# A graph layer on one core: the split of b2 and the first node loads move to later places in the opening

## The chip, the cores and the metric

The kernel runs on one core of a Trainium2 chip. The metric is the device time of one execution in microseconds (us); lower is better. The core has five engines with their own instruction streams, which run in their written order and wait for one another by semaphores: PE (matrix products), DVE (vector), ACT (scalar functions), POOL (GpSimd) and SP (which only issues transfers). ACT and POOL issue transfers too.

## The reference

```
h   = relu(layernorm(x))                         # x: 100000 nodes x 128, fp32
msg = relu(h[src] + edge_attr)                   # 25000 edges, sorted by dst
agg = segment_sum(msg, dst)
y   = relu(((1 + eps) * h + agg) @ W1 + b1) @ W2 + b2
out = x + y
```

## The kernel before

**Blocks, pairs and groups.** The nodes are cut into 196 blocks of 512. The matrix work is done block by block; two blocks are a pair (pair p is blocks 2p and 2p+1), and one load of x (`load_x`, 512 KB) or one store of the output serves a pair. The edges are cut into 49 groups of 512.

**The node side.** DVE takes the statistics of a block (`node_stats`, L656, two instructions), ACT the square root for four blocks at once (`deviations`, or `early_nodes` at L1032 for the first twelve blocks), DVE makes scale and offset of it (L664 to L666 for the first twelve, else L796 to L806), and ACT writes the normalised h_t (`normalise`, L998, four instructions a block). PE transposes h_t into ps_h and adds the messages of the block with two selection matrices (`transpose_and_sum`, L1138 and L1146); ACT copies it out (hT, L1011); PE multiplies by W1 (`up`, L1153); ACT adds b1 (uT, L1016); PE multiplies by W2 (`down`, L1165); DVE adds x (`add`, o_t, L845); ACT issues the store (L978).

**The edge side.** POOL gathers x of the sources of a group (L528, four gathers a group), DVE takes their statistics (L675), ACT the root, DVE the offsets (L806), POOL writes z_t (`normalise_edges`, L545, in two halves at two steps), DVE adds the edge attributes (`edge_sum`, L693), SP stores the messages to memory (L432), and when they have landed SP loads three windows of messages for each of two pairs (`load_messages`, L420, v_t). For each pair POOL then makes `rel` (L586), ACT m_hi (L1006), DVE the selection matrices `sel` (L827) and m_lo (L817), and only then can PE do the sums of the pair's blocks. Group 3's messages are the first that pair 4 needs; pairs 2 and 3 need the store of group 2.

**The bias b2.** For half of the blocks PE adds b2 with one more matmul (L1161), of rows `b2_rows`. DVE splits b2 into three bf16 parts (`split_b2`, L754 to L762, seven instructions), ACT spreads the result over the rows (`spread_b2`, L1050). PE waits for it (`s_der`) ahead of `down` of block 1.

**What sets the order.** Each engine runs `step(i, c)` over steps 0, 1, 2, ... (24 of them, then a loop over rounds, then a tail). A step does each stage for the block that lies a fixed lag behind: statistics of block t at DVE's step t, h_t of block t - 5, PE's sums at place t - 8, and so on. In the opening the first twelve blocks have an order by hand: the products of blocks 0 to 3 are done at places -4 to -1, blocks 4 to 7 at 0 to 3, blocks 8 to 11 at 6 to 9 (`block_at`), `NORMED_AT` says at which step of ACT which h_t is written, and their statistics are taken by `early_nodes`. Their x is loaded by SP: blocks 8 to 11 by two `load_x` in `group(0, 1)`, which stand behind the message loads of pairs 0 and 1 and ahead of the store of group 2. Blocks 12 to 23 are loaded by ACT in its steps 4, 6, ... 14. From step 16 on ACT loads blocks t + 8 and t + 9 in every even step t. Instructions behind a waiting one on the same engine wait too.

Of the kernel before, what the change touches and what calls it, by code (L numbers as in the profile page):

```python
# [41 lines left out]
X_EARLY = 12  # L42
EARLY = 12

U = 24
# [41 lines left out]
def gnn_layer(nc, x, pairs, dst_flat, indices, edge_attr, w1, b1, w2, b2, eps, out):  # L87
# [21 lines left out]
    with ctx:  # L109
# [182 lines left out]
        def block_at(place):  # L292

            return place + 4 if place < 4 else place + 2 if 6 <= place < 10 else None

        def run_product(stage, i, c, lag):

            i, c = i + (c - lag) // U, (c - lag) % U
            if isinstance(i, int) and -4 <= i * U + c < (8 if lag == STORE_LAG else 12):
                n = block_at(i * U + c)  # L300
                if n is not None and not (lag == STORE_LAG and n >= 8):
                    stage(0, n)
            elif not isinstance(i, int) or 0 <= i * U + c < N_BLOCKS:
                stage(i, c)
# [46 lines left out]
        def no(i, c):  # L351

            return i * U + c
# [16 lines left out]
        def load_x(eng, i, c):  # L370
            if isinstance(i, int) and no(i, c) == LAST - 1:
                for b, first in ((0, no(i, c) * BLOCK), (1, LAST_BASE)):
                    eng.dma_start(x_t[:, c + b, :, :], x[first:first + BLOCK, :].rearrange("(p j) f -> p j f", j=TILES)
                                  ).then_inc(x_loaded[c // 2], 16)
            else:
                eng.dma_start(x_t[:, c:c + 2, :, :].rearrange("p b j f -> p b (j f)"),
                              x[bass.ds(no(i, c) * BLOCK, 2 * BLOCK), :].rearrange("(b p j) f -> p b (j f)", b=2, j=TILES)
                              ).then_inc(x_loaded[c // 2], 16)
# [3 lines left out]
        def _(sp):  # L382
# [31 lines left out]
            def load_messages(p, slot):  # L414

                at_least(sp, lo_ready, p - V_SLOTS + 1)
                sp.load(start_regs, starts[0:1, bass.ds(p * WINS, WINS)])
                for w in range(WINS):
                    s = sp.snap(start_regs[w], min_val=0, max_val=EDGES - WIN_EDGES)
                    sp.dma_start(v_t[:, slot, w, :], msgs[bass.ds(s, WIN_EDGES), :]).then_inc(v_loaded[slot], 16)  # L420

            def group(i, q):

                g = i * UB + q
                known = isinstance(i, int)
                z = z_t[:, q % Z_SLOTS, :, :].rearrange("p j f -> p (j f)")
                sp.wait_ge(v_ready, g + 1)
                if known and g == N_GROUPS - 1:
                    sp.dma_start(msgs[g * GROUP:EDGES, :].rearrange("(p j) f -> p (j f)", j=TILES), z[0:LAST_ROWS, :]
                                 ).then_inc(v_stored, 16)  # L430
                else:
                    sp.dma_start(msgs[bass.ds(g * GROUP, GROUP), :].rearrange("(p j) f -> p (j f)", j=TILES), z  # L432
                                 ).then_inc(v_stored, 16)
                if not known or g + EA_SLOTS < N_GROUPS:
                    load_attr(g + EA_SLOTS, q % EA_SLOTS)
                if not known or g + UB < N_GROUPS:
                    sp.dma_start(ind_t[:, q, :, :].rearrange("p s j -> p (s j)"), indices[bass.ds((g + UB) * 128, 128), :]
                                 ).then_inc(ind_loaded[q], 16)
                if known and g == 0:
                    return  # L440
                sp.wait_ge(v_stored, 16 * g + 16)
                for b in range( 4 if known and g == N_GROUPS - 1 else 2):
                    load_messages(2 * g - 2 + b, (2 * q - 2 + b) % V_SLOTS)
                if known and g == 1:
                    load_x(sp, 0, 8)
                    load_x(sp, 0, 10)

# [191 lines left out]
        def _(dve):  # L639
# [91 lines left out]
            def early_nodes(blocks):  # L731
                for c in blocks:
                    last = node_stats(0, c)
                    if c % BATCH == BATCH - 1:
                        last.then_inc(s_early, 1)
# [112 lines left out]
            def step(i, c):  # L848
                if isinstance(i, int) and i * U + c == 0:
                    select(0, 1)  # L850
                    edge_low(0, 1)
                    early_sum(2)
                    select(0, 3)
                    edge_low(0, 3)
                    early_nodes((8, 9, 10, 11))
                if isinstance(i, int) and i * U + c == 3:
                    split_b2()
                if isinstance(i, int) and i * U + c == 5:
                    early_scales(2)
                run(rows_stats, i, c)  # L860
                run_product(add, i, c, ADD_LAG)
                batch_ended = c % BATCH == 0
                if batch_ended:
                    run(reciprocals, i, c, 1)
                run_product(add_b2, i, c, B2_LAG)
                selected = isinstance(i, int) and i * U + c < 5
                if (c - SELECT_LAG) % 2 == 1 and not selected:
                    run_product(select, i, c, SELECT_LAG)
                if batch_ended:
                    run(node_factor, i, c, 1)  # L870
                if (c - LOW_LAG) % 2 == 1 and not selected:
                    run_product(edge_low, i, c, LOW_LAG)
                if batch_ended:
                    run(offsets, i, c, 1)
                if (c - SUM_LAG) % BATCH == 0:
                    run_edges(edge_sum, i, c, SUM_LAG)
# [88 lines left out]
        def _(act):  # L965
# [15 lines left out]
            def deviations(i, c):  # L981
                k = c // BATCH
                act.wait_ge(stats_ready, i * (U // BATCH) + k + 1)
                rows = rows_of(i, c)
                sd, squares = std[:, k, rows], stats[:, k, rows, 2]
                sc.activation(sd, squares, ACT.Sqrt, bias=lneps[:], scale=1.0 / D).then_inc(std_ready, 1)
# [43 lines left out]
            def early_nodes(k):  # L1030
                act.wait_ge(s_early, k + 1)
                sc.activation(std[:, k, 0:NN], stats[:, k, 0:NN, 2], ACT.Sqrt,  # L1032
                              bias=lneps[:], scale=1.0 / D).then_inc(early_std, 1)
# [13 lines left out]
            def spread_b2():  # L1047
                act.wait_ge(s_prm, 64)
                act.wait_ge(s_b2, 1)
                sc.activation(b2_rows[:, :, :], b2_mix[:, :].unsqueeze(1).broadcast_to([128, TILES, D]),  # L1050
                              ACT.Copy).then_inc(s_der, 1)

            NORMED_AT = {0: 5, 1: 6, 5: 7, 8: 8, 9: 9, 10: 10, 11: 11}

            def step(i, c):
                if isinstance(i, int) and i == 0 and c % 2 == 0 and 4 <= c < U - X_EARLY + 4:
                    load_x(act, 0, X_EARLY + c - 4)
                if isinstance(i, int) and i * U + c == 6:
                    spread_b2()
                opening = isinstance(i, int) and i * U + c < EARLY + NORM_LAG  # L1060
                if opening and c in (0, 1):
                    edge_high(0, 2 * c + 1)
                if (c - STORE_LAG) % 2 == 0:
                    run_product(store, i, c, STORE_LAG)

                    if not (isinstance(i, int) and i * U + c < STORE_LAG):
                        run(lambda i, c: load_x(act, i, c), i, c, STORE_LAG - U)
                run_product(copy_h, i, c, COPY_LAG)
                if opening and c in NORMED_AT:
                    normalise(0, NORMED_AT[c])  # L1070
                if not opening:
                    run(normalise, i, c, NORM_LAG)
                if c % BATCH == BATCH - 1 and not (opening and c < 8):
                    run(deviations, i, c)
                run_product(bias_relu, i, c, RELU_LAG)
                if opening and c == 6:
                    early_nodes(2)
                if opening and c == 7:
                    deviations(0, 3)
                    edge_high(0, 5)  # L1080
                if opening and c == 8:
                    edge_high(0, 7)
                    deviations(0, 7)
                if (c - HIGH_LAG) % 2 == 1 and not (opening and c < 8):
                    run_product(edge_high, i, c, HIGH_LAG)
# [150 lines left out]
```

## Time and profile before

| | us |
|---|---|
| median of 3 runs | 612.27 (611.81 to 612.95) |
| the profiled execution | 614.37 |
| its span, first to last instruction | 612.7 |
| PE busy | 569.0 (93%) |
| ACT busy | 566.1 (92%) |
| DVE busy | 553.8 (90%) |

The transfers moved 162.22 MB, 265 GB/s in the mean. A row of the timeline gives start, duration, engine, line, operation, output and inputs, the count where equal instructions are merged, and in brackets the idle time before it and what ended that. Digits are left out of names there: `b_rows` is b2_rows, `b_mix` is b2_mix, `ps_o` any of its buffers. Times of the timeline are from the start of the span.

### The profile page before, as it was taken

The numbers are of one execution on the slowest core, as the hardware profiler recorded it, in microseconds if no ns is written. First come the engines' busy times: TensorE is split into PE (matmuls) and PEld (weight loads), VectorE is DVE, ScalarE is ACT, GpSimd is POOL, SyncE is SP. The second block draws the span as 40 slices with busy tenths as digits, with TensorE's granted clock in tenths as the row PEclk, the third lists the DMA queues.
The fourth block names the chain that finished last, engine by engine and source line by source line (L and its number), as shares of the span: only waits on it lengthen the run. The fifth ranks groups of instructions, "written<-read, shape, count | busy, mean of one in ns | idle before, by whom it ended". The sixth has DMA issues, their size and how long they took to land.

```text
span 612.7 us, 15671 instructions
## 1 busy us (share of the span) xinstructions
PE 569.0 (93%) x3631; PEld 458.0 (75%) x3631; DVE 553.8 (90%) x1423; ACT 566.1 (92%) x1332; POOL 334.8 (55%) x571
## 2 busy tenths in 40 slices
PE   1068889999999999999999999999999999999997
PEld 0046667788788887887888878878878888788785
DVE  7667899999999999999999999999999999998874
ACT  1757599999999999999999999999999999999993
POOL 7766785655655655655565656656656556521100
PEclk9979899999999999999999999999999999999999
DMA  5684989989988989999889989889899899886424
GB/s 158 209 263 115 320 265 295 321 279 300 292 275 288 313 263 293 303 279 294 290 271 304 297 270 293 299 271 317 277 272 319 276 278 316 263 258 205 132 105 151
DMA packets 123885, 162.22 MB, mean 265 GB/s; under 512 B 19987, under 2 KB 58128, under 8 KB 123852
## 3 DMA queue, kind: packets, MB, share of 16 engines
q10 hardware_dynamic: 53122, 99.67, 48.9%
q1 hardware_dynamic: 64458, 49.32, 26.9%
q0 software_dynamic: 6272, 12.86, 6.8%
q8 instruction: 12, 0.20, 0.1%
q14 instruction: 21, 0.17, 0.1%
HBM read 97.39 MB, written 64.40 MB: 264 GB/s over the span
## 4 chain that ended last, share of the span: by engine, by line
PE 85%; DMA 4%; POOL 3%; DVE 2%; issue 2%; ACT 1%; SPq 1%; ACTq 0%; POOLq 0%; DVEq 0%
PE ps_u L1153 27%; PE ps_o L1165 27%; PE ps_h L1146 15%; PE ps_h L1138 13%; PE ps_o L1161 3%; POOL xs_t L528 2%; DMA msgs<-z_t 1%; DMA xs_t<-in_x,ind_t 1%; DMA x_t<-in_x 1%; POOL z_t L545 1%; DMA ind_t<-in_indices 1%; SPq L420 0%; ACT hT L1011 0%; DVE sel L827 0%; DVE stats L656 0%
## 5 line engine op out<-in xcount | busy, mean ns | idle before, releaser
L998 ACT ACTIVATE h_t<-x_t,nbias,rstd 128x128 f32<-128x128 f32 x784 | 390.1, 835 | 2.8 <-DVE nbias L666 1.5
L1165 PEld LDWEIGHTS ps_o<-w_sb,uT 128*128 128x128 f32 x1568 | 205.5, 192 | 81.5 <-issue 68.1
L528 POOL DMA_INDIRECT xs_t<-in_x,ind_t x196 | 200.8, 1025 | 52.1 <-issue 48.4
L1153 PE MATMUL ps_u<-hT,w_sb 128*128 128x512 f32 x392 | 209.5, 616 | 9.3 <-ACT hT L1011 8.8
L1165 PE MATMUL ps_o<-w_sb,uT 128*128 128x128 f32 x1568 | 206.4, 275 | 0.2 <-ACT uT L1016 0.2
L1016 ACT ACTIVATE uT<-ps_u,b_sb 128x512 f32<-128x512 f32 x196 | 201.0, 1025 | 3.4 <-PE ps_u L1153 3.4
L1011 ACT ACTIVATE hT<-ps_h 128x512 f32<-128x512 f32 x196 | 183.5, 936 | 5.2 <-PE ps_h L1146 3.9
L845 DVE TENSOR_TENSOR o_t<-ps_o,x_t 128x512 f32<-128x512 f32 x196 | 133.6, 682 | 37.0 <-PE ps_o L1165 35.0
L656 DVE BATCH_NORM_STATS2 stats<-x_t 128x6 f32<-128x256 f32 x392 | 147.4, 418 | 0.4 <-DMA x_t<-in_x 0.4
L1138 PE MATMUL ps_h<-ident,h_t 128*128 128x128 f32 x784 | 119.1, 275 | 15.4 <-ACT h_t L998 15.4
L1146 PE MATMUL ps_h<-sel,m_hi 128*128 128x344 f32 (+1 forms) x392 | 126.0, 335 | 6.4 <-DVE m_lo L817 6.4
L545 POOL TENSOR_SCALAR z_t<-xs_t,rstd,nbias 128x128 f32<-128x128 f32 x184 | 84.1, 463 | 87.4 <-DVE nbias L806 85.9
L1146 PE MATMUL ps_h<-sel,m_lo 128*128 128x344 f32 (+1 forms) x392 | 109.7, 300 | 0.0
L1138 PEld LDWEIGHTS ps_h<-ident,h_t 128*128 128x128 f32 x784 | 93.5, 143 | 20.0 <-ACT h_t L998 15.8
L827 DVE TENSOR_SCALAR sel<-offs,rel 128x344 fp32r<-128x344 f32 (+1 forms) x294 | 99.2, 393 | 4.0 <-POOL rel L586 4.0
L1006 ACT ACTIVATE m_hi<-v_t 128x384 fp32r<-128x384 f32 x98 | 84.7, 865 | 2.5 <-DMA v_t<-msgs 2.5
L586 POOL TENSOR_TENSOR rel<-v_t,base 128x3 f32<-128x3 f32 x97 | 29.4, 303 | 100.9 <-DMA v_t<-msgs 87.7
L1146 PEld LDWEIGHTS ps_h<-sel,m_hi 128*128 128x128 f32 x392 | 75.5, 193 | 7.0 <-DVE sel L827 7.0
L1146 PEld LDWEIGHTS ps_h<-sel,m_lo 128*128 128x128 f32 x392 | 76.0, 194 | 0.0
L1153 PEld LDWEIGHTS ps_u<-hT,w_sb 128*128 128x128 f32 x392 | 63.9, 192 | 11.6 <-ACT hT L1011 9.6
L835 DVE TENSOR_TENSOR x_t<-x_t,b_sb 128x512 f32<-128x512 f32 x104 | 70.7, 680 | 0.0
L817 DVE SCALAR_TENSOR_TENSOR m_lo<-v_t,m_hi 128x384 fp32r<-128x384 f32 x98 | 54.0, 551 | 0.0
(82 smaller groups left out, 227.1 us busy)
## 6 DMA issues: line engine op xcount, KB each, us to landing
out<-o_t ACTq DMA_DIRECT2D x97, 512.0 KB, 3.5
x_t<-in_x ACTq DMA_DIRECT2D x91, 512.0 KB, 5.9
v_t<-msgs SPq DMA_DIRECT2D x294, 66.0 KB, 2.4
msgs<-z_t SPq DMA_DIRECT2D x48, 264.0 KB
ea_t<-in_edge_attr SPq DMA_DIRECT2D x48, 256.0 KB, 5.9
xs_t<-in_x,ind_t POOLq DMA_INDIRECT x196, 3.7
x_t<-in_x SPq DMA_DIRECT2D x6, 512.0 KB, 4.9
ind_t<-in_indices SPq DMA_DIRECT2D x43, 4.0 KB, 5.5
```

Source lines behind the costliest of these rows:

```text
L528: pool.indirect_dma_start(out=xs_t[:, slot, j, :], out_offset=None, in_=x, in_offset=bass.IndirectOffsetOnAxis(ap=ind_t[:, slot, 0, j:j + ...
L545: last = nc.gpsimd.tensor_scalar(z[:, j, 0:D], xs[:, j, :], scale[:, j:j + 1], shift[:, j:j + 1], ALU.mult, ALU.add)
L656: last = ve.bn_stats(stats[:, k, o + j:o + j + 2, :].rearrange("p a b -> p (a b)"), x_t[:, c, j:j + 2, :].rearrange("p j f -> p f j"))
L827: last = ve.tensor_scalar(sel[:, s, w, :, 0:n], offs[:, :, 0:n], rel[:, p, w:w + 1], None, ALU.is_equal)
L845: ve.tensor_tensor(o_t[:, s, :, :].rearrange("p j f -> p (j f)"), ps_o[c % 4][:], x_t[:, c, :, :].rearrange("p j f -> p (j f)"), ALU.add). ...
L998: last = sc.activation(h_t[:, c % H_SLOTS, j, :], x_t[:, c, j, :], ACT.Relu, bias=nbias[:, k, o + j:o + j + 1], scale=rstd[:, k, o + j:o + ...
L1011: sc.activation(hT[:, c % 4, :], ps_h[c % 2][:], ACT.Copy).then_inc(hT_ready, 1)
L1016: sc.activation(uT[:, c % 4, :], ps_u[c % 2][:], ACT.Relu, bias=b1_sb[:]).then_inc(uT_ready, 1)
L1138: te.matmul(ps[:, 128 * j:128 * j + 128], h_t[:, c % H_SLOTS, j, :], ident[:], is_transpose=True, start=(j == 0), stop=False, skip_group_c ...
L1146: last = te.matmul(o, part[:, s, w, :], sel[:, s, w, :, first - CUTS[w]:end - CUTS[w]], start=False, stop=(w == pieces[-1][0] and part is ...
L1153: te.matmul(ps_u[c % 2][:], w1_sb[:], hT[:, c % 4, :], start=True, stop=True).then_inc(psu_ready, 1)
L1165: last = te.matmul(ps[:, 128 * j:128 * j + 128], uT[:, c % 4, 128 * j:128 * j + 128], w2_sb[:], start=(j == 0 and not b2_by_pe(i, c)), sto ...
```

## The change

Five edits, all in the opening. SP loads blocks 8 to 11 behind the message loads of pairs 2 and 3 (in `group(0, 2)`), no longer behind those of pairs 0 and 1. DVE splits b2 directly behind m_lo of pair 1. DVE takes the statistics of blocks 8 and 9 in step 6 and of 10 and 11 in step 8, and their scales in step 9. ACT spreads b2 in step 7 behind uT of block 1, takes the root of blocks 8 to 11 in step 9, and writes their h_t at steps 10 to 13. ACT loads blocks 12 to 23 in its steps 8, 10, ... 18.

```diff
@@ SP, group(i, q)
-                if known and g == 1:
+                if known and g == 2:
                     load_x(sp, 0, 8)
                     load_x(sp, 0, 10)
@@ DVE, step(i, c)
                     edge_low(0, 3)
-                    early_nodes((8, 9, 10, 11))
-                if isinstance(i, int) and i * U + c == 3:
                     split_b2()
-                if isinstance(i, int) and i * U + c == 5:
+                if isinstance(i, int) and i * U + c == 9:
                     early_scales(2)
...
+                if isinstance(i, int) and i * U + c in (6, 8):
+                    early_nodes((c + 2, c + 3))
@@ ACT, step(i, c)
-            NORMED_AT = {0: 5, 1: 6, 5: 7, 8: 8, 9: 9, 10: 10, 11: 11}
+            NORMED_AT = {0: 5, 1: 6, 5: 7, 10: 8, 11: 9, 12: 10, 13: 11}
...
-                if isinstance(i, int) and i == 0 and c % 2 == 0 and 4 <= c < U - X_EARLY + 4:
-                    load_x(act, 0, X_EARLY + c - 4)
-                if isinstance(i, int) and i * U + c == 6:
-                    spread_b2()
+                if isinstance(i, int) and i == 0 and c % 2 == 0 and 8 <= c < U - X_EARLY + 8:
+                    load_x(act, 0, X_EARLY + c - 8)
...
-                if opening and c == 6:
+                if opening and c == 9:
                     early_nodes(2)
                 if opening and c == 7:
+                    spread_b2()
                     deviations(0, 3)
```

On DVE, behind m_lo of pair 2 (L817), the sum of group 3 (L693) and the first output (L845) before the change, and then the same place after it:

```order
L817 SCALAR_TENSOR_TENSOR m_lo<-v_t,m_hi 128x384
L675 BN_STATS stats<-xs_t 128x6
L835 TENSOR_TENSOR x_t<-x_t,b_sb 128x512
L693 SCALAR_TENSOR_TENSOR z_t<-z_t,ea_t 128x4x128
L845 TENSOR_TENSOR o_t<-ps_o,x_t 128x512
```

```order
L817 SCALAR_TENSOR_TENSOR m_lo<-v_t,m_hi 128x384
L656 BN_STATS stats<-x_t 128x6 x4
L675 BN_STATS stats<-xs_t 128x6
L835 TENSOR_TENSOR x_t<-x_t,b_sb 128x512
L693 SCALAR_TENSOR_TENSOR z_t<-z_t,ea_t 128x4x128
L845 TENSOR_TENSOR o_t<-ps_o,x_t 128x512
```

The statistics of blocks 8 and 9 now stand ahead of the edge statistics, the sum of group 3 and the output.

On ACT, from h_t of block 7 (L998) to the deviation of group 3 (L986), before the change and after it:

```order
L998 ACTIVATE h_t<-x_t,nbias,rstd 128x128 x4
L376 DMA x_t<-in_x 128x2x512
L1050 ACTIVATE b_rows<-b_mix 128x512
L1011 ACTIVATE hT<-ps_h 128x512
L1016 ACTIVATE uT<-ps_u,b_sb 128x512
L1032 ACTIVATE std<-stats,lneps 128x16
L1011 ACTIVATE hT<-ps_h 128x512
L1016 ACTIVATE uT<-ps_u,b_sb 128x512
L986 ACTIVATE std<-stats,lneps 128x4
```

```order
L998 ACTIVATE h_t<-x_t,nbias,rstd 128x128 x4
L1011 ACTIVATE hT<-ps_h 128x512
L1016 ACTIVATE uT<-ps_u,b_sb 128x512
L1011 ACTIVATE hT<-ps_h 128x512
L1016 ACTIVATE uT<-ps_u,b_sb 128x512
L1050 ACTIVATE b_rows<-b_mix 128x512
L986 ACTIVATE std<-stats,lneps 128x4
```

The spread (L1050) stood ahead of hT of block 1 and now stands behind uT of block 1; the root of blocks 8 to 11 (L1032) has left the piece.

On ACT, from the root over four blocks and a group (L986, 20 columns, step 15) to hT of block 9 (L1011, step 16), before the change and after it:

```order
L986 ACTIVATE std<-stats,lneps 128x20
L978 DMA out<-o_t 128x2x512
L376 DMA x_t<-in_x 128x2x512
L1011 ACTIVATE hT<-ps_h 128x512
```

```order
L986 ACTIVATE std<-stats,lneps 128x20
L376 DMA x_t<-in_x 128x2x512
L978 DMA out<-o_t 128x2x512
L376 DMA x_t<-in_x 128x2x512
L1011 ACTIVATE hT<-ps_h 128x512
```

The load of blocks 20 and 21 has come into this piece, ahead of the store of blocks 4 and 5 and the load of blocks 24 and 25.

## Rows read from the trace of the kernel before

**Rows 1.** The page's chain that ended last, by engine

```profile
PE 85%; DMA 4%; POOL 3%; DVE 2%; issue 2%; ACT 1%; SPq 1%; ACTq 0%; POOLq 0%; DVEq 0%
```

**Rows 2.** Busy time by stretch; columns are named in its first line

```profile
core 0: us, PE busy (x) PEld busy (x) DVE busy (x) ACT busy (x) POOL busy (x), PEclk, DMA share, GB/s
...
46.00:50.00 4.00, 1.69 (x15) 1.48 (x14) 1.92 (x6) 2.02 (x6) 3.54 (x7) 1.00 0.06 17
...
62.00:70.00 8.00, 7.24 (x53) 6.26 (x51) 7.06 (x19) 2.13 (x4) 5.47 (x9) 1.00 0.97 319
70.00:80.00 10.00, 8.62 (x44) 6.47 (x44) 8.05 (x22) 8.44 (x19) 7.96 (x13) 0.83 1.00 345
...
200.00:300.00 100.00, 100.00 (x650) 80.90 (x649) 95.42 (x246) 100.00 (x239) 58.88 (x96) 1.00 0.91 287
```

**Rows 3.** The chain in order of time (start, duration, what), 0 to 120 us

```profile
30.00 5.64 DMA x_t<-in_x
...
50.41 0.70 DVE z_t L693
51.12 4.21 DMA msgs<-z_t
...
57.72 1.87 DMA v_t<-msgs
...
61.76 7.42 DMA xs_t<-in_x,ind_t
...
92.83 1.12 PE ps_u L1153 x2
```

**Rows 4.** Timeline of SP's queue, 23 to 60 us

```profile
29.53 0.94 SPq L376 DMA_DIRECT2D x_t<-in_x  x2
32.51 0.36 SPq L432 DMA_DIRECT2D msgs<-z_t  x1
...
39.98 3.67 SPq L420 DMA_DIRECT2D v_t<-msgs  x6
...
56.62 3.70 SPq L420 DMA_DIRECT2D v_t<-msgs  x6
```

**Rows 5.** Timeline of DVE, 33 to 80 us

```profile
33.90 1.41 DVE L656 BATCH_NORM_STATS2 stats<-x_t 128x6 f32<-128x256 f32 x4
...
37.34 0.21 DVE L754 CAST b_part<-b_sb 128x128 bf16<-128x128 f32 x1
...
48.08 1.01 DVE L827 TENSOR_SCALAR sel<-offs,rel 128x344 fp32r<-128x344 f32 x3 [2.09 <-POOL rel L586]
49.01 0.55 DVE L817 SCALAR_TENSOR_TENSOR m_lo<-v_t,m_hi 128x384 fp32r<-128x384 f32 x1
...
69.21 0.43 DVE L675 BATCH_NORM_STATS2 stats<-xs_t 128x6 f32<-128x256 f32 x1 [0.94 <-DMA xs_t<-in_x,ind_t]
...
76.92 0.69 DVE L845 TENSOR_TENSOR o_t<-ps_o,x_t 128x512 f32<-128x512 f32 x1 [1.88 <-PE ps_o L1165]
```

**Rows 6.** Timeline of POOL: z_t of group 3, and the gather used at 79.72 us

```profile
44.58 0.88 POOL L545 TENSOR_SCALAR z_t<-xs_t,rstd,nbias 128x128 f32<-128x128 f32 x2 [3.53 <-DVE nbias L806]
...
72.00 0.95 POOL L528 DMA_INDIRECT xs_t<-in_x,ind_t  x1 [0.30 <-issue]
```

**Rows 7.** Timeline of PE: `up` of block 9 and of block 10

```profile
71.38 1.13 PE L1153 MATMUL ps_u<-hT,w_sb 128*128 128x512 f32 x2 [2.14 <-ACT hT L1011]
...
73.76 1.91 PE L1153 MATMUL ps_u<-hT,w_sb 128*128 128x512 f32 x2
```

**Rows 8.** Timeline of ACT and its queue: b2_rows, h_t of block 8, hT, a load

```profile
39.70 0.63 ACT L1050 ACTIVATE b_rows<-b_mix 128x512 bf16<-128x512 f32 x1 [4.37 <-DVE b_mix L762]
...
45.33 1.64 ACT L998 ACTIVATE h_t<-x_t,nbias,rstd 128x128 f32<-128x128 f32 x4
...
65.37 0.60 ACT L1011 ACTIVATE hT<-ps_h 128x512 f32<-128x512 f32 x1 [0.52 <-PE ps_h L1146]
...
70.14 0.49 ACTq L376 DMA_DIRECT2D x_t<-in_x  x1
```

## The prediction

> **What bounds the kernel now.** I read four views. The chain that ended last gives PE 85% of the span [rows 1]. The table of stretches says when: between 200 and 300 us PE is busy without a gap, at the full granted clock of 1.00 (2.4 GHz), with ACT full and DVE at 95.42 of 100 [rows 2]. The chain in order of time puts the start of that unbroken run at 92.83 us [rows 3]. From there the same matmuls follow until the tail, so nothing in this change can alter that part. What counts is how much earlier or later than 92.83 us the run begins, and all edits lie before that.
>
> Ahead of it the chain runs through the messages, not through the products. Its pieces: the loads of blocks 8 to 11 are issued at 29.53 and hold DVE until 35.64 (30.00 + 5.64); the split of b2 follows on DVE from 37.34, its spread (`b_rows`) on ACT at 39.70, after 4.37 us in which ACT did nothing [rows 3 to 5, 8]. Behind `b_rows` in ACT's order stand the copy hT of block 1 and everything after it, the deviation of edge group 3 too. POOL waits 3.53 us for the offsets `nbias` that DVE makes of this deviation, and begins `z_t` of group 3 at 44.58 [rows 6]. Only behind both halves of `z_t` does POOL compute `rel` of pair 2, which DVE awaits until 48.08 and PE (idle 2.3 of the 4 us from 46 to 50) with it [rows 2, 5]. The sum of group 3 is at 50.41, its store at 51.12 takes 4.21, the loads of pair 4 come at 56.62, POOL's gather behind `rel` of pair 4 is issued at 61.76 and lands 7.42 later; DVE's edge stats at 69.21, ACT's std and hT of block 9, and PE's `up` at 71.38 hang on it [rows 3, 4, 5, 7].
>
> **The change, part by part.** I write -x for earlier.
>
> 1. Split and spread of b2. Nothing is added. DVE can do the split right behind `m_lo` of pair 1, near 34.0, since it no longer stands behind stats that wait for loads; it is 2.3 us long (37.34 to the start of `b_rows` at 39.70), so it ends near 36.3, while ACT is busy with h_t of block 7 and the copies. The spread now follows uT of block 1. hT of block 1 goes from 40.3, behind the spread, to near 35.4, behind h_t of block 7, and PE's 4 us hole there closes. Cost: nothing, since PE first needs `b_rows` in `down` of block 1, which stands behind the sums of block 4.
>
> 2. The group 3 deviation then waits for its own edge stats. Its gathers were under way before 34, and the split before stood between the two halves of the stats (37.34 to 39.6) without a wait behind it, so they had landed by then; I take 38 to 39 for the deviation and 39.5 for `nbias`. POOL, however, is busy with its gathers until 41.05 (44.58 less its wait of 3.53). So `z_t` of group 3 moves by **-3.5 us** at most [rows 6], and `rel` and `sel` of pair 2 with it: from 48.08 to 44.6. Are the messages there? The store at 32.51 now has no 1 MB of SP's ahead of it and no loads of blocks 12 to 15 beside it. Before, it was 7.5 us from that store to the loads of pair 2 (39.98), and 5.5 from the next store (51.12) to its loads (56.62). With 5.5 the loads start at 38.0, and as pair 4 was there at 59.6, 3.0 behind the start of its loads, pair 2 is there at 41.0 [rows 3, 4]. That is before 44.4, so POOL's order is the limit and not the transfer.
>
> The Trainium skill, "DMA: Bandwidth & Descriptors", section "Queues, rings and completion order", says that each DMA engine takes turns between the queues that have work, packet by packet, so SP's own loads stand ahead of the store in its ring while ACT's only share with it. By that rule the store gains by more than half from the SP move; the 7.5 us against 5.5 agree with work ahead of it, without telling the two apart, and the sum doesn't hang on it.
>
> 3. The node stats of blocks 8 to 11. Eight instructions of DVE, four for 1.41 us [rows 5], move from a place where DVE waited anyway to behind `m_lo` of pairs 2 and 3. `m_lo` of pair 2 now ends near 46.1 (49.56 less 3.5), then come the stats of blocks 8 and 9, and only behind them the edge stats and the sum of group 3. So that sum goes from 50.41 to 50.41 - 3.5 + 1.4 = 48.3: **+1.4 us** given back. It holds if x_t of block 8 has landed at 46.1: issued behind the six message loads of 3.67 us [rows 4], at 41.7, it has 4.4 us, and the load issued at 30.00 took 5.64 in a fuller queue [rows 3]. Bounds of this piece: 0 and +1.2 late (5.64 - 4.4); I take 0, since the queues are nearly empty (17 GB/s from 46 to 50 before) [rows 2].
> The second four stats end near 52.5, and the deviation of blocks 8 to 11 on ACT, which now stands ahead of hT of block 5, waits for them, as do h_t of blocks 8 to 11 (1.64 us each) [rows 8]. ACT then has from 52.9: 0.9 us for the scales, four h_t (6.5), four hT and four uT (4.5 as they follow each other), two m_hi and a std (1.1): 65.9, against 65.97 for the end of hT of block 8 before. It loses the head start of the copies, but that was followed by a rest: 5.87 of the 8 us from 62 to 70 ACT was idle, waiting for the gather's std [rows 2]. So it costs nothing if it ends by 67.5; the cover is 1.6 us.
>
> 4. The message path carries the -2.1 on: store at 49.0, loads of pair 4 at 54.5, gather 59.7, landed 67.1, std 67.6. DVE waited 0.94 us for it at 69.21 [rows 5] and its own order is earlier by 1.8 or more by the same sum, so the gather still ends last.
>
> 5. ACT's loads of blocks 12 to 23 come four steps later each. Those of blocks 12 to 19 still come before their stats by more than a load's 5 to 6 us, as the order of steps has them four steps apart. But blocks 20 and 22 are now loaded in the steps in which blocks 24 and 26 are: one more issue, 0.49 us [rows 8], between that std and hT of block 9, **+0.45 us**. The 1 MB that is moved into this stretch costs DMA time in one that was full (shares 0.97 and 1.00, 319 and 345 GB/s) [rows 2]: 1.05 MB / 345 GB/s = 3.0 us of the queues. Bounds for the path: 0 and 3.0. I take 0 in the sum, because the loads are asked for last (near 67.6) and the next gathers and stores have slack: the gather issued at 72.00 is used at 79.72 [rows 6].
>
> Sum: -3.5 + 1.4 + 0.45 = **-1.65 us** at PE's `up` of block 9, and the same at 92.83 if what follows is in the same order. The profiled execution took 614.37 us (span 612.7), 2.1 above the median of 612.27; by its time the sum is 612.7, and on the median 612.27 - 1.65 = 610.6.
>
> **The rivals.**
>
> A. *More comes out.* Before, PE stood idle 2.14 us ahead of 71.38 and then ran slow: the `up` pair at 73.76 took 1.91, and the granted clock was 0.83 over 70 to 80 [rows 2, 7]. Its `down` of block 8 was late for this, and DVE waited 1.88 us for it at 76.92 [rows 5]. If PE's hole shrinks under the point where the clock falls, DVE's wait goes too: -1.65 - 1.4 = -3.05, 609.2 us. Against it: a hole of about 1.4 us remains by my sum, and others of 1 us appear ahead of it.
> The Trainium skill, "TensorE: Matmul & The Clock Gate", Part 1, says that the slow clock is the default and activity releases it. By that rule the longer wait for pair 2 (PE idle from near 41 to 46.2) makes the sums of block 4 run slow, where they ran fast at 49.71 before. Priced from rows (1.9 for 1.0 per `up`) that is 2 us of PE, hidden here, since ACT is the later one until block 8.
>
> B. *The gain is eaten between 46 and 66.* If x_t of block 8 or 10 lands 1 us late, or ACT's run from 52.9 takes over 1.6 us longer (it has no rest in it), the std of the gather is no longer what ends last. The gain is then 0 to 0.9: 611.4 to 612.3, I say 611.8. For: the cover of 1.6 is small, and ACT's run is a sum of a dozen terms. Against: its pieces are measured back to back.
>
> C. *The moved megabyte is on the path (slower).* In the stretch from 68 to 80 the queues would have to move 12 x 345 = 4.1 MB plus 1.05, in less time than before. If the gathers behind 67.6 land 3.0 us later, the edge stats (slack 7.7 less the usual 5 to 6) wait, and with them std, scales and h_t of blocks 16 up, in two groups one after the other: -1.65 + 3.0 = +1.35, 613.6 us. It decides from a latency of 7.7 us, and the gather of 61.76 had 7.42 already [rows 3, 6]. Against: that gather had the same loads beside it in either order, and the moved loads are needed late.
>
> D. *The change doesn't do what it says*: the store at 32.51 is slow for another reason (the attributes and gathers beside it) and pair 2 comes no sooner. Then POOL waits for pair 2 at 43 to 44.4, nothing more is lost: 0 to -1.2, 611.9.
>
> **How the numbers follow.** Forecast 0.45 (own range 609.8 to 611.3), A 0.16, B 0.22, C 0.12, D 0.05. A measurement of this kernel can tell about 0.2%, 1.2 us, from no change: faster is below 611.05, slower above 613.5. Faster: most of the forecast's share (0.40) and A, 0.56. Same: the rest of it, B and D and a part of C, 0.33. Slower: 0.11. The range reaches from A with its slack (608.7) to just short of C's centre, 613.0.
>
> **What the profile would show.** Right: no idle on ACT ahead of `b_rows`, hT of block 1 near 35.4; `z_t` of group 3 at 41.1; `sel` of pair 2 at 44.6; the store of group 3 near 49; the gather's edge stats near 67.1; PE's unbroken run from 91.2. Wrong: DVE waiting for x_t at 46 (B), ACT busy without rest up to that std (B), DVE waiting for xs_t at the edge stats after 72 (C), loads of pair 2 still at 39 (D), no slow matmuls after 70 (A). The forecast fails above all if DVE or the queues between 72 and 92 us absorb what came before.

## The result and the profile after

| | before | after |
|---|---|---|
| median, 6 runs each, us | 612.94 (611.81 to 613.67) | 614.81 (614.02 to 615.51) |
| ratio to before, 95% interval | | 1.0034 [1.0021, 1.0047] |
| span of the profiled execution, us | 612.7 | 613.9 |

The changed kernel is slower, where I forecast 610.6 and faster. 614.81 lies outside my range. The change did what I said until about 74 us. By 87 us its lead was gone, and by 99 us it was 1.45 us behind. The profiled executions took 614.37 us (before) and 615.51 us (after).

**The opening, as forecast.** Timeline of the changed kernel, ACT, 34 to 40 us: hT of block 1 and the spread of b2, neither with a wait ahead of it. (PE's lines stand one lower in the changed kernel: L1152 is the L1153 of before.)

```profile
35.02 0.57 ACT L1011 ACTIVATE hT<-ps_h 128x512 f32<-128x512 f32 x1
...
38.03 0.62 ACT L1050 ACTIVATE b_rows<-b_mix 128x512 bf16<-128x512 f32 x1
```

Timeline of POOL, then of DVE, 41 to 50 us: z_t of group 3 began at 44.58 before [rows 6], `sel` of pair 2 at 48.08 [rows 5], the sum of group 3 at 50.41 [rows 3].

```profile
41.30 0.87 POOL L545 TENSOR_SCALAR z_t<-xs_t,rstd,nbias 128x128 f32<-128x128 f32 x2
...
44.33 0.18 POOL L586 TENSOR_TENSOR rel<-v_t,base 128x3 f32<-128x3 f32 x1
```

```profile
44.55 1.01 DVE L827 TENSOR_SCALAR sel<-offs,rel 128x344 fp32r<-128x344 f32 x3 [4.30 <-POOL rel L586]
...
46.23 1.43 DVE L656 BATCH_NORM_STATS2 stats<-x_t 128x6 f32<-128x256 f32 x4 [0.20 <-DMA x_t<-in_x]
...
48.49 0.68 DVE L693 SCALAR_TENSOR_TENSOR z_t<-z_t,ea_t 128x512 f32<-128x512 f32 x1
```

**Block 9 is earlier too.** PE's `up` of block 9 began at 71.38 and DVE waited 1.88 us ahead of the output at 76.92 [rows 5, 7]. Timelines of PE and of DVE, 69 to 75 us, after:

```profile
69.86 1.12 PE L1152 MATMUL ps_u<-hT,w_sb 128*128 128x512 f32 x2 [1.93 <-ACT hT L1011]
```

```profile
73.77 0.69 DVE L845 TENSOR_TENSOR o_t<-ps_o,x_t 128x512 f32<-128x512 f32 x1 [0.63 <-PE ps_o L1164]
```

That is -1.52 at `up`, and -3.15 at the output of block 8. The gather that ended last before [rows 5] doesn't any more: DVE takes its statistics without a wait, in a stretch (62 to 70 us) in which it is busy 8.00 of 8 us.

```profile
67.23 0.42 DVE L675 BATCH_NORM_STATS2 stats<-xs_t 128x6 f32<-128x256 f32 x1
```

**Then the lead is lost.** SP's queue, 59 to 84 us. Before, the store of group 5 was issued at 73.10 and the loads of its messages (pair 8 first) began at 78.66, 5.56 us later. After, it is 70.89 and 79.91, 9.02 us. First before, then after:

```profile
73.10 0.45 SPq L432 DMA_DIRECT2D msgs<-z_t  x1
...
78.66 3.95 SPq L420 DMA_DIRECT2D v_t<-msgs  x6
```

```profile
59.37 0.35 SPq L432 DMA_DIRECT2D msgs<-z_t  x1
...
66.02 4.81 SPq L420 DMA_DIRECT2D v_t<-msgs  x6
...
70.89 0.99 SPq L432 DMA_DIRECT2D msgs<-z_t  x1
...
79.91 3.67 SPq L420 DMA_DIRECT2D v_t<-msgs  x6
```

The chain in order of time after, 59 to 93 us, goes through just these transfers; before, it came through the gather issued at 61.76 and then through DVE and PE, and the store of 73.10 wasn't in it [rows 3]:

```profile
59.37 5.11 DMA msgs<-z_t
...
70.89 8.15 DMA msgs<-z_t
...
80.97 5.04 DMA v_t<-msgs
...
87.17 2.08 PE ps_u L1152 x2
```

ACT's queue, 67 to 73 us, after, says what lay beside the store: the loads at 67.69 and 71.11 are those of blocks 20 and 22, moved here by the change; each is followed by the store of the output and the load that were there before (blocks 24 and 26).

```profile
67.69 0.37 ACTq L376 DMA_DIRECT2D x_t<-in_x  x1
68.10 0.48 ACTq L978 DMA_DIRECT2D out<-o_t  x1
68.62 0.49 ACTq L376 DMA_DIRECT2D x_t<-in_x  x1
...
71.11 0.38 ACTq L376 DMA_DIRECT2D x_t<-in_x  x1
71.53 0.54 ACTq L978 DMA_DIRECT2D out<-o_t  x1
72.10 0.52 ACTq L376 DMA_DIRECT2D x_t<-in_x  x1
```

What pair 8's late messages did: timelines of ACT, POOL and PE, 85 to 93 us, after. ACT stands 3.07 us ahead of m_hi with hT behind it, and POOL's `rel` is 3.07 us later than the 83.14 it had before. PE is idle 4.25 us and its next `up` pair takes nearly twice the usual time. The first fence is of before: there ACT came to m_hi of pair 8 at 85.90 only, without a wait.

```profile
83.14 0.21 POOL L586 TENSOR_TENSOR rel<-v_t,base 128x3 f32<-128x3 f32 x1 [1.00 <-DMA v_t<-msgs]
...
85.90 0.51 ACT L1006 ACTIVATE m_hi<-v_t 128x384 fp32r<-128x384 f32 x1
```

```profile
86.03 0.52 ACT L1006 ACTIVATE m_hi<-v_t 128x384 fp32r<-128x384 f32 x1 [3.07 <-DMA v_t<-msgs]
...
86.21 0.19 POOL L586 TENSOR_TENSOR rel<-v_t,base 128x3 f32<-128x3 f32 x1 [5.42 <-DMA v_t<-msgs]
...
87.17 2.08 PE L1152 MATMUL ps_u<-hT,w_sb 128*128 128x512 f32 x2 [4.25 <-ACT hT L1011]
```

The stretches (columns as in [rows 2]), before and then after. From 70 to 82 us PE did one microsecond more than before; from 82 to 94 it did 1.8 less, at a granted clock of 0.72 instead of 1.00.

```profile
70.00:82.00 12.00, 10.42 (x56) 7.97 (x57) 10.05 (x27) 10.27 (x24) 9.66 (x14) 0.86 0.95 319
82.00:94.00 12.00, 9.55 (x52) 6.54 (x51) 11.83 (x33) 11.15 (x28) 8.71 (x14) 1.00 0.87 255
```

```profile
70.00:82.00 12.00, 11.40 (x67) 8.49 (x69) 11.30 (x33) 11.48 (x28) 7.99 (x12) 1.00 1.02 375
82.00:94.00 12.00, 7.75 (x31) 5.42 (x30) 6.59 (x16) 8.93 (x23) 6.52 (x11) 0.72 0.83 246
```

The loss has two parts. hT of block 12 was still 2.71 us ahead of before (80.21 against 82.92), hT of block 13 was 0.20 behind (86.52 against 86.32): that is ACT's wait of 3.07. Then the slow matmuls behind PE's hole make DVE's output late, with it the scale and offset that stand behind it on DVE, and with these ACT's h_t. Timelines of DVE and of ACT, 90 to 100 us, after:

```profile
94.10 0.69 DVE L845 TENSOR_TENSOR o_t<-ps_o,x_t 128x512 f32<-128x512 f32 x1 [1.28 <-PE ps_o L1164]
```

```profile
96.61 0.88 ACT L998 ACTIVATE h_t<-x_t,nbias,rstd 128x128 f32<-128x128 f32 x2 [1.11 <-DVE nbias L806]
```

So hT of block 17 is 1.45 behind (99.15 against 97.70). The `up` that stood at 92.83 before (block 15) [rows 3] comes at 94.62. From there the distance hardly changes: the spans differ by 1.2 us, the medians by 1.9.

From 200 to 300 us nothing differs that could matter (PE 99.58, clock 1.00, against 100.00 in [rows 2]).

### The profile page after: what moved, and what is told of

Same layout as the page of the kernel before. It is cut to its first block, busy times and chain, and to the rows that moved or that the text cites. A ratio compares the mean times of both kernels' runs of the same rounds, so it can differ in the third digit from the quotient of the medians.

```text
span 613.9 us, 15625 instructions
## 1 busy us (share of the span) xinstructions
PE 566.9 (92%) x3585; PEld 459.0 (75%) x3631; DVE 553.7 (90%) x1423; ACT 565.6 (92%) x1332; POOL 335.7 (55%) x571
## 4 chain that ended last, share of the span: by engine, by line
PE 85%; DMA 6%; POOL 2%; SPq 2%; DVE 2%; issue 2%; ACT 1%; ACTq 0%; POOLq 0%; DVEq 0%
PE ps_o L1164 28%; PE ps_u L1152 27%; PE ps_h L1145 16%; PE ps_h L1137 13%; DMA msgs<-z_t 3%; PE ps_o L1160 2%; POOL xs_t L528 1%; SPq L420 1%; DMA v_t<-msgs 1%; DMA x_t<-in_x 1%; POOL z_t L545 1%; SPq L417 1%; DMA ind_t<-in_indices 1%; DVE z_t L693 0%; ACT h_t L998 0%
## 5 line engine op out<-in xcount | busy, mean ns | idle before, releaser
L998 ACT ACTIVATE h_t<-x_t,nbias,rstd 128x128 f32<-128x128 f32 x784 | 387.9, 824 | 3.3 <-DVE nbias L806 1.6
L1152 PE MATMUL ps_u<-hT,w_sb 128*128 128x512 f32 x392 | 209.0, 615 | 6.7 <-ACT hT L1011 6.7
L1016 ACT ACTIVATE uT<-ps_u,b_sb 128x512 f32<-128x512 f32 x196 | 198.6, 1013 | 2.7 <-PE ps_u L1152 2.6
L1011 ACT ACTIVATE hT<-ps_h 128x512 f32<-128x512 f32 x196 | 181.1, 924 | 4.0 <-PE ps_h L1145 2.6
L845 DVE TENSOR_TENSOR o_t<-ps_o,x_t 128x512 f32<-128x512 f32 x196 | 133.8, 683 | 34.5 <-PE ps_o L1164 32.5
L1152 PEld LDWEIGHTS ps_u<-hT,w_sb 128*128 128x128 f32 x392 | 64.1, 192 | 8.1 <-ACT hT L1011 7.5
L817 DVE SCALAR_TENSOR_TENSOR m_lo<-v_t,m_hi 128x384 fp32r<-128x384 f32 x98 | 54.0, 551 | 0.0
```

The lines of the kernel that those rows point to most:

```text
L845: ve.tensor_tensor(o_t[:, s, :, :].rearrange("p j f -> p (j f)"), ps_o[c % 4][:], x_t[:, c, :, :].rearrange("p j f -> p (j f)"), ALU.add). ...
L998: last = sc.activation(h_t[:, c % H_SLOTS, j, :], x_t[:, c, j, :], ACT.Relu, bias=nbias[:, k, o + j:o + j + 1], scale=rstd[:, k, o + j:o + ...
L1011: sc.activation(hT[:, c % 4, :], ps_h[c % 2][:], ACT.Copy).then_inc(hT_ready, 1)
L1016: sc.activation(uT[:, c % 4, :], ps_u[c % 2][:], ACT.Relu, bias=b1_sb[:]).then_inc(uT_ready, 1)
L1152: te.matmul(ps_u[c % 2][:], w1_sb[:], hT[:, c % 4, :], start=True, stop=True).then_inc(psu_ready, 1)
```

## The experiments

Theory M: the four-step delay of ACT's loads puts 1 MB beside the store of group 5 and the loads of pair 8, and this is the whole loss; the rest of the change gains. Its rival E: an earlier opening can't keep its gain, whatever ACT's loads do. Each ratio is against the kernel before on the same chip, whose medians were 613.51 (runs 1 to 4), 613.22 (5 to 8) and 614.01 (9 to 12). The last three columns are of one profiled execution each. The very last one is the time that ACT took from hT of block 9 to hT of block 13, the piece in which the lead was lost; it hangs less than `rel` does on how early the opening ended. Before, PE's slow matmuls [rows 7] fall into this piece. The diffs are shortened.

| kernel | median, us | ratio, 95% interval | store of group 5 to loads of pair 8 | `rel` of pair 8 at | block 9 to 13, us |
|---|---|---|---|---|---|
| before | | 1 | 73.10 to 78.66 | 83.14 | 15.59 |
| the change | 614.81 | 1.0034 [1.0021, 1.0047] | 70.89 to 79.91 | 86.21 | 17.31 |
| 1 loads back | 612.04 | 0.9972 [0.9961, 0.9983] | 70.84 to 77.19 | 82.73 | 14.09 |
| 2 loads alone | 615.57 | 1.0042 [1.0024, 1.0061] | 72.64 to 79.15 | 85.80 | 16.82 |
| 3 b2 alone | 611.63 | 0.9969 [0.9957, 0.9981] | 69.72 to 76.61 | 82.45 | 14.10 |
| 4 caught up | 611.35 | 0.9966 [0.9955, 0.9977] | 69.69 to 76.43 | 82.44 | 13.94 |
| 5 stores cut | 611.19 | 0.9963 [0.9949, 0.9976] | 70.54 to 78.05 | 83.60 | 14.15 |
| 6 half back | 614.07 | 1.0012 [1.0001, 1.0023] | 72.19 to 79.58 | 86.12 | 15.92 |
| 7 b2, rel early | 609.61 | 0.9949 [0.9930, 0.9968] | 69.25 to 75.07 | 80.94 | 14.27 |
| 8 nodes alone | 610.88 | 0.9964 [0.9953, 0.9974] | 69.40 to 76.30 | 81.91 | 14.35 |
| 9 the change again | 614.39 | 1.0013 [0.9999, 1.0028] | 70.59 to 78.86 | 85.06 | 16.51 |
| 10 only block 20 | 613.56 | 1.0000 [0.9983, 1.0017] | 71.78 to 78.67 | 83.81 | 15.42 |
| 11 b2, rel, loads | 610.21 | 0.9938 [0.9921, 0.9955] | 69.67 to 75.84 | 82.39 | 14.78 |
| 12 change, rel, loads | 611.35 | 0.9957 [0.9941, 0.9972] | 70.42 to 77.05 | 82.86 | 13.96 |

**1. ACT's loads back.** The changed kernel with the loads of blocks 12 to 23 at their old steps.

```diff
-   ... and 8 <= c < U - X_EARLY + 8: load_x(act, 0, X_EARLY + c - 8)
+   ... and 4 <= c < U - X_EARLY + 4: load_x(act, 0, X_EARLY + c - 4)
```

> The changed kernel with one part undone: ACT loads blocks 12 to 23 in steps 4 to 14 again. Theory M (the megabyte that ACT's loads of blocks 20 and 22 bring beside those of 24 and 26 lengthens the store of group 5 and the loads of pair 8): the store of group 5 is back near 5 us (8.15 in the changed kernel), ACT waits under 1 us for pair 8 at m_hi, and the time is 2.5 to 4 us below the changed kernel's, near 611. Theory E (the opening is ahead and asks for its messages while the queues are full, whatever is loaded when): the store still takes 7 us or more, and the time is within 1 us of the changed kernel's, near 614.5. Beside it the loads of blocks 12 to 15 stand beside the store of group 2 again, which may take some of the gain (pair 2 later by 1 to 3 us).

0.9972: with the loads back the other four edits gain. 0.28% is 1.7 us. My sum for these four is -3.5 + 1.4 = -2.1, since the +0.45 belongs to the loads.

**2. The loads alone.** The kernel before with the same two lines exchanged the other way round, nothing else.

> The kernel before with this part alone: ACT loads blocks 12 to 23 four steps later. Theory M: the megabyte is in the full stretch here too, pair 8 is late, and the time is 1.5 to 4 us above the kernel before. Theory E: the opening is not ahead, so nothing meets; within 1 us of the kernel before.

1.0042: the delay alone costs as much as the whole change does. E falls by run 1, in which the earlier opening keeps its gain, and run 2 shows that the loads cost without the other edits, as M says. How they cost in this kernel its trace shows only in part. From block 9 to block 13 it took 16.82 us, but block 9 was 1.44 us earlier than before (hT of block 1 already 0.94). So hT of block 13, with the messages of pair 8 as late as 85.80, came at 86.11 and not behind the 86.32 of before. The profiled execution (614.12) was the fastest of its eight; it shows no loss.

**3. b2 alone.** The kernel before with the split ahead of the statistics of blocks 8 to 11 and the spread in step 7.

```diff
                     edge_low(0, 3)
+                    split_b2()
                     early_nodes((8, 9, 10, 11))
-                if isinstance(i, int) and i * U + c == 3:
-                    split_b2()
@@ ACT
-                if isinstance(i, int) and i * U + c == 6:
-                    spread_b2()
                 if opening and c == 7:
+                    spread_b2()
```

> The kernel before with the split of b2 behind m_lo of pair 1 (ahead of the node stats) and its spread behind uT of block 1, and nothing else moved. Theory M: z_t of group 3 moves from 44.6 to 41.1 us, sel of pair 2 from 48.1 to 44.6 (or to 43.5 plus the wait for its messages, landed near 43), no 1.4 us is given back, no transfer is moved: 2 to 3.5 us below the kernel before, near 610. Theory E: the earlier messages meet the full queues as in the changed kernel: no gain or a loss, 612.5 to 614.

0.9969, the same as run 1, and a little less than the 2 to 3.5 us expected (1.9). z_t of group 3 began at 41.08 and `sel` of pair 2 at 44.58, as in the changed kernel. The move of the node loads wasn't needed for the gain.

**4. Caught up.** The changed kernel, but ACT's loads make up for their late start, so that none is later than step 14. They begin at step 8, as in the change.

```diff
-   ... and 8 <= c < U - X_EARLY + 8: load_x(act, 0, X_EARLY + c - 8)
+   first_loads = {8: 12, 9: 14, 10: 16, 11: 18, 12: 20, 14: 22}   # step: block
+   if i == 0 and c in first_loads: load_x(act, 0, first_loads[c])
```

> The changed kernel, but ACT's first loads start at step 8 and catch up: blocks 12, 14, 16, 18, 20 and 22 in steps 8, 9, 10, 11, 12 and 14, so that from step 12 on each transfer stands where it stood before. They fall into 43 to 58 us, where the queues had room (82 and 200 GB/s). Theory M: the gain of the opening stays: 2 to 4 us below the changed kernel, near 611. Theory E: within 1 us of the changed kernel, near 614.5.

0.9966. Same bytes, same start, only the end is out of the way of the stores of messages. SP's queue, 69 to 81 us, and the stretch 82 to 94 us of this kernel:

```profile
69.69 0.35 SPq L432 DMA_DIRECT2D msgs<-z_t  x1
...
76.43 4.26 SPq L420 DMA_DIRECT2D v_t<-msgs  x6
```

```profile
82.00:94.00 12.00, 10.81 (x65) 8.09 (x64) 11.06 (x28) 11.68 (x29) 10.36 (x16) 1.00 0.82 248
```

PE does 10.81 of 12 us here at full clock, where the change has 7.75 at 0.72.

**5. Other bytes taken out.** The changed kernel with its loads left as they are, but of the output stores of blocks 4 to 7 only 16 partitions of the first block are written: 1.0 MB less in this stretch, and as many issues.

```diff
+   elif isinstance(i, int) and no(i, c) in (4, 6):
+       act.dma_start(<16 partitions of block no(i, c)>, o_t[0:16, 2 * k])
    else:
        act.dma_start(out[bass.ds(no(i, c) * BLOCK, 2 * BLOCK), :] ...
```

> The changed kernel with work left out: of the output stores of blocks 4 to 7, which ACT issues in steps 16 and 18 beside the moved loads, only the first 16 of 128 partitions of the first block are stored (1.0 MB less in that stretch; the number of issues and their order stay). Theory bytes (the queues are full, any megabyte less does it): the store of group 5 falls from 8.15 us to 5 to 6, and the time is 2 to 3.5 us below the changed kernel's, a ratio of 0.996 to 0.999 to the kernel before. Theory order (it is that two loads of x stand in ACT's queue one behind the other, ahead of what matters, or that the extra issues hold ACT): no more than 0.7 us below the changed kernel's, ratio 1.002 to 1.005.

0.9963. So it is the bytes, not the place of the issue in ACT's order: with a different megabyte gone from the same stretch the loss goes too. In the trace it doesn't go where I had expected it. From the store of group 5 to its loads it was still 7.51 us, against 9.02 in the changed kernel and 5.56 before, but ACT came to m_hi of pair 8 at 83.97 without a wait.

**6. Half back.** Of the two late loads only block 22's stays late.

```diff
+   first_loads = {8: 12, 9: 14, 10: 16, 12: 18, 14: 20, 18: 22}
```

> The changed kernel with half of the megabyte taken out of the stretch: ACT loads blocks 12, 14, 16, 18 and 20 in steps 8, 9, 10, 12 and 14, and block 22 in step 18 as the change has it. Theory bytes: the loss over the caught-up kernel grows faster than the bytes once the messages of pair 8 end last, so half the bytes give a third to a half of it: 0.7 to 1.7 us above the caught-up kernel, ratio to before 0.998 to 0.9995. Theory order: loads that stand in pairs cost their full share only while two of them meet a store, so with one of two pairs left about half of the loss, 1.7 us or more.

1.0012, above the 0.998 to 0.9995 that I expected. One late load takes away all of the gain. POOL's row for pair 8 in this kernel:

```profile
86.12 0.20 POOL L586 TENSOR_TENSOR rel<-v_t,base 128x3 f32<-128x3 f32 x1 [5.24 <-DMA v_t<-msgs]
```

It is nearly as late as the 86.21 with both loads late, but a part of that comes from ahead: hT of block 1 was at 36.07 in this execution, 1.05 later than in the changed kernel's. From block 9 to block 13 it took 15.92, against 13.94 with no late load (run 4) and 16.51 and 17.31 with two (run 9, the change).

**7. `rel` of pair 2 earlier.** Run 3, and POOL computes `rel` of pair 2 behind the first half of z_t of group 3, no longer behind both.

```diff
-                if isinstance(i, int) and i * U + c in (6, 8):
-                    relative(0, c - 1)
+                if isinstance(i, int) and i * U + c in (5, 8):
+                    relative(0, 5 if c == 5 else 7)
```

> The kernel with b2 alone moved, and POOL computes rel of pair 2 in step 5, behind the first half of z_t of group 3, and no longer behind its second half. If POOL's order still sets the start of pair 2 (it is 3.3 us behind the first half): sel of pair 2 is 2 us earlier, near 42.5, and the store of group 3 up to 2 us earlier. If the opening is what bounds: 1 to 2 us below the kernel with b2 alone, ratio to before 0.993 to 0.996. If DVE and the queues between 70 and 92 us cap the gain: within 0.6 us of it, ratio 0.996 to 0.998.

0.9949, as forecast, but not by the way that I gave. `sel` of pair 2 begins at 43.93, only 0.65 earlier than in run 3 instead of 2, because now the messages end last: their loads began at 40.58 (39.15 in run 3), and POOL waited 0.86 for them ahead of `rel`. The sum of group 3, at 47.15, isn't earlier at all (46.91 in run 3). What the rest of the gain comes from I haven't found, and the intervals of runs 3 and 7 overlap.

**8. The nodes alone.** The kernel before with SP's loads, the statistics, scales and h_t of blocks 8 to 11 moved as in the change; b2 and ACT's loads as before.

> The kernel before with SP's loads of blocks 8 to 11 and their statistics, scales and h_t later as in the change, but b2 and ACT's loads where they were. If the whole gain of the opening is the place of b2: split near 38.3 (it stands in step 3, with no stats ahead), spread near 40, as before; within 0.8 us of the kernel before, ratio 0.999 to 1.001. If the loads of SP ahead of the store of group 2 mattered by themselves: 1 to 2 us below it.

0.9964, where I had expected almost nothing. The split stood late only because statistics that waited for their loads stood ahead of it; take those away and it begins at 34.16 where it is. ACT's row for the spread, 4.37 us of wait before [rows 8]:

```profile
36.54 0.63 ACT L1051 ACTIVATE b_rows<-b_mix 128x512 bf16<-128x512 f32 x1 [1.73 <-DVE b_mix L762]
```

The loads of pair 2 began earlier too (36.98 against 39.98), but `sel` of pair 2, at 44.32, waited for POOL's order as in run 3 and not for them. Moving b2 or moving the nodes closes the same hole, and both together (run 1) give no more than either.

**9. The change again.**

> The changed kernel once more, timed beside the others of this set. If nothing but the change's megabyte makes the loss: ratio to before 1.002 to 1.005 again, rel of pair 8 near 86 us, the store of group 5 near 8 us.

1.0013, against 1.0034 the first time and 1.002 to 1.005 expected; the intervals just overlap. Pair 8 was late again (`rel` at 85.06, the store of group 5 7.39 us in the chain, PE's hole 3.46 us). The stretch 82 to 94 us:

```profile
82.00:94.00 12.00, 8.49 (x43) 6.17 (x43) 8.64 (x25) 9.79 (x24) 7.51 (x13) 0.86 0.86 246
```

PE 8.49 at 0.86, between before (9.55) and the first profile (7.75). The size of the loss isn't settled by the two measurements; that it is no gain holds in both.

**10. Only block 20 late.** The counterpart of run 6.

```diff
+   first_loads = {8: 12, 9: 14, 10: 16, 12: 18, 14: 22, 16: 20}
```

> The half-back kernel with the other half left in: ACT loads blocks 12, 14, 16, 18 and 22 in steps 8, 9, 10, 12 and 14, and blocks 20 and 21 in step 16 beside 24. If it is bytes anywhere between 67 and 80 us: the same as the half-back kernel, ratio 1.000 to 1.002, rel of pair 8 near 86. If it is what lies right beside the store of group 5 and the loads of pair 8 (steps 18 and on): near the caught-up kernel, ratio 0.996 to 0.998, rel of pair 8 near 82.5 to 84.

1.0000. The time is that of the first theory (bytes anywhere), `rel` of pair 8 at 83.81 that of the second, so the run doesn't decide between them. This load is issued near the loads of the messages of pair 6 (SP needed 5.18 us for the six from 66.54, against 3.67 in run 3, but 5.43 in run 4 too), the other one near those of pair 8; that each costs through the messages next to it isn't shown. Over run 4's 0.9966 run 6 costs 0.46%, this one 0.34%, both loads together 0.68% (0.47% by run 9): they don't add up.

**11 and 12. What is best.** Run 7 with the loads as in run 4, and the changed kernel with both.

> The kernel with b2 moved and rel of pair 2 early (0.9949), and ACT's first loads in steps 8, 9, 10, 11, 12 and 14, so that the store of group 2 has only SP's two loads beside it. If the messages of pair 2 (m_hi waits 2.3 us for them) are what is left at 43 us: sel of pair 2 0.8 us earlier and the time 0.3 to 1 us below, ratio 0.993 to 0.995. If the stretch from 70 to 92 us caps it: the same, 0.9945 to 0.9955.

> The changed kernel with the caught-up loads of ACT and rel of pair 2 early. The statistics of blocks 8 and 9 then stand ahead of the sum of group 3 and wait for x_t until 46 us, so the earlier rel only helps PE: within 0.8 us of the caught-up kernel, ratio 0.9955 to 0.9975, and above the kernel with b2 and rel.

0.9938 and 0.9957. In run 12 `sel` of pair 2 is earlier still (42.34, against 43.40 in run 11), but the sum of group 3 is at 48.36, against 46.25: the four statistics of blocks 8 and 9, which the change puts ahead of it, cost the 1.4 us that step 3 said, and more, since they wait 2.28 us for x_t there. The lowest ratios are therefore those of the two kernels that leave the nodes alone and move b2 and `rel` (runs 7 and 11). Whether the loads of run 4 add to it isn't settled, nor quite that run 11 is below run 12, since the intervals overlap.

## Why the prediction was wrong

- **Step 1, b2: right.** Forecast hT of block 1 at 35.4, measured 35.02. That the node loads had to go for this was wrong reading: run 3 has the gain without it, run 8 without moving b2.
- **Step 2, -3.5 at z_t of group 3: right.** Forecast 41.1 and `sel` at 44.6, measured 41.30 and 44.55. The messages were there earlier than I had it (loads at 35.83, not 38.0), and POOL's order was the limit, which run 12 confirms: with `rel` moved ahead in it, `sel` begins at 42.34.
- **Step 3, +1.4: right.** Forecast 48.3, measured 48.49, with a wait of 0.20 for x_t. ACT's root over blocks 8 to 11 came at 52.61 (52.9 forecast).
- **Step 4: right in the number, not in the path.** The store at 49.20 (49.0), the root of the gather at 67.68 (67.6). I had the gather still end last. It didn't: DVE came to its statistics at 67.23 without a wait, and its own order, busy 8.00 of 8 us, set the time. That both come out at the same time is luck. The sum at `up` of block 9, -1.65, was measured as -1.52.
- **Step 5, the moved megabyte: this is the step that failed.** Its other term held: the one more issue was +0.45, and from the root to hT of block 9 it went from 1.06 to 1.53 us. Of the megabyte I wrote "I take 0 in the sum" of 0 to 3.0, because "the next gathers and stores have slack: the gather issued at 72.00 is used at 79.72". That row proves the slack of a gather and says nothing of the store. The messages of pair 8, which go through the store of group 5, had 2.8 us on ACT before (there for `rel` at 83.14, used by m_hi at 85.90), but the change brings ACT there 2.9 us earlier (86.03 less its wait of 3.07), so in the changed kernel they had none. The loads began 9.02 us behind the store's issue, not 5.56: 3.5 us, near the 3.0 us that I had worked out for 1.05 MB at 345 GB/s, and from these loads to `rel` it went from 4.48 to 6.30. I had the price and put it off the path. That the price fits so well is in part luck, since the stretch wasn't as full as I took it: from 70 to 82 us 375 GB/s went through, against 319 before. So the last step of the sum failed too, "the same at 92.83 if what follows is in the same order": that `up` came at 94.62, +1.8 and not -1.65.
- **Rival A: came as well.** The hole ahead of block 9 was 1.93 us, and the clock stayed at 1.00 over 70 to 80 where it had been 0.83. The output of block 8 was 3.15 earlier, as against the 3.05 of the rival. Up to here the change was worth what A said.
- **Rival C: the right cause, the right price, the wrong carrier.** It had 613.6 and a 12% chance. I let it act on the gathers behind 67.6 only; it acted on the store of group 5, which then stopped ACT ahead of m_hi. C's sum also lacked the clock: the 4.25 us hole that follows was paid for again with matmuls at nearly twice their time, by the profiles another 1.25 us between hT of block 13 and hT of block 17. Rivals B and D didn't occur: ACT had rest before the root at 67.68 (busy 3.94 of the 8 us from 62 to 70), and the loads of pair 2 were early. Of B only this much came true, that the gather no longer ended last; it was DVE's order that did, and it cost nothing against my sum.

In the profiles the account is then this: the change comes to block 12 with a lead of 2.7 us, loses 2.9 to the wait for pair 8 and 1.25 more to the slow matmuls behind it, and is 1.45 late at block 17; the medians differ by 1.9. The part of the slow matmuls is read from the trace, no run takes them out alone.

The Trainium skill, "DMA: Bandwidth & Descriptors", section "Queues, rings and completion order", says that a DMA engine serves the queues that have work in turn, packet by packet. The trace agrees in so far as queues share: the way from SP's store to its loads became 3.5 us longer without one more byte on SP's own queue in this stretch, and the loss went with loads taken out of ACT's (run 4) or stores (run 5). That the turns go by packet no run here shows. I cited this rule for the store of group 2 and didn't apply it to the store that mattered.

## What to carry to other kernels

A transfer that is "asked for last" isn't free because its own reader can wait: look at every other transfer that will be in flight beside it, and at the slack of each one's reader. The one to check first is a round trip through memory (store, wait, load), since the delay can enter it twice (here 3.5 us up to the loads, 1.8 from them to `rel`). When several edits come together, ask whether one of them alone removes the wait; here either of two did (b2, the nodes), and a third (ACT's loads) brought the cost.

## What the runs showed that I had not expected

- From the issue of a 264 KB store to the loads that wait for it: 5.56 us before, 9.02 with two more loads of 512 KB beside it, of which the chain gives 8.15 to the store itself. For the store of group 2 it was 3.1 (32.73 to 35.83, after). With one load more (run 6) it was 7.39, and in run 4, with none, 6.74.
- A hole of 1.93 us on PE left the granted clock at 1.00 (2.4 GHz), one of 2.14 before was followed by a stretch at 0.83, one of 4.25 by matmuls at half the rate (1.2 GHz): 2.08 us for the `up` pair instead of 1.12. The length of the hole alone doesn't decide: before, PE was idle 2.31 us ahead of 49.71, and the `up` pair behind it took 1.05. The Trainium skill, "TensorE: Matmul & The Clock Gate", Part 1, has the slow clock as the state that activity releases; the sums from 46 to 50 us agree, which ran at 0.50 behind a hole of 5.60 us, with PE busy 3.61 of 4 us. That slow stretch seems to have cost nothing, as rival A's working said: ACT waited 0.46 us for PE at 49.26, but then 2.66 for DVE's statistics ahead of its root at 52.61. Two rows of the stretches of after:

```profile
46.00:50.00 4.00, 3.61 (x9) 2.55 (x11) 3.80 (x11) 1.47 (x3) 2.11 (x3) 0.50 0.26 82
...
70.00:80.00 10.00, 9.70 (x61) 7.60 (x63) 9.30 (x26) 10.00 (x25) 7.20 (x12) 1.00 1.02 370
```

- The same kernel, measured twice, gave 1.0034 and 1.0013. Here one measurement said that there is no gain better than it said the size of the loss.
